# The second router's logits carried as eight columns beside the hidden state

### What does this kernel compute?

```python
    # second attention; x is the plain layer norm of h
    q, k, v = silu(x @ Wq), silu(x @ Wk), silu(x @ Wv)     # 12 heads of 16
    energy = jnp.einsum('bhnd,bhmd->bhnm', q, k) * decay   # causal, per head
    out = jnp.einsum('bhnm,bhmd->bhnd', energy, v)
    out = out * jax.nn.sigmoid(x @ Wg1 @ Wg2)
    out = _layernorm(out @ Wo, ln_w, ln_b)
...
    h = h + _L1_attn_ref(_layernorm(h, axis=-1), ...)
    h = h + _L1_ffn_ref(_layernorm(h, axis=-1), ...)
...
    # second expert layer; flat is the plain layer norm of h
    logits = flat @ router_w.T                             # 8 experts
    probs = jax.nn.softmax(logits, axis=-1)
    topk_probs, topk_idx = jax.lax.top_k(probs, 2)
```

### What does the change do?

The rows of `H`, `xn`, `wo`, `lnw` and `ao` grow from 192 to 200 columns. The eight further columns hold the router's product, which passes the same steps as the row: the input's share comes with the values' projection (`wqk2`, eight more columns) and is scaled by `input_logits`; the attention's share comes with the output's projection; `lnw` holds 1.0 for the scale and the bias's product. For that the router's weights are centred, multiplied with the layer norm's weight and multiplied with the transposed output weights (`woT`, a new load), by small matmuls beside the first routing and the first expert layer and behind it. The transposes of `xn`, the copies of them and the logits' matmuls go. VectorE's `input_logits` stands ahead of `weigh` in each step; the projection of the next tile waits for it, as it reads and rewrites that bank. GpSimd's `residual` waits for it too and moves into the step. The last row's normalisation moves to GpSimd, but for its eight columns.

```diff
             def transposed(b):
 
                 if b >= 1:
                     pe.wait_ge(batch_copied, b)
-                if b >= 4:
-                    pe.wait_ge(xn_last, b - 3)
-                    for c in range(2):
-                        last = tr(bank(XT_BANK, P, P, c * P), xn[:, b - 4, c * D2:c * D2 + P], ident)
-                if b < T:
-                    pe.wait_ge(xn_ready, T + HALF + b + 1)
-                    for c in range(2):
-                        last = tr(bank(XT_BANK, P, P, (2 + c) * P), xn[:, b, c * D2:c * D2 + P], ident)
+                pe.wait_ge(xn_ready, T + HALF + b + 1)
+                for c in range(2):
+                    last = tr(bank(XT_BANK, P, P, c * P), xn[:, b, c * D2:c * D2 + P], ident)
                 last.then_inc(batch_done, 1)
...
                     pe.wait_ge(gate_ready, t)
+                    pe.wait_ge(ext_ready, t)
...
-                            high = mm(bank(GV_BANK, P, D, V_0), xT[D2:P, t, c, :], wqk2[D2:P, c, V_0:W_END], c == 0, c == 2)
+                            high = mm(bank(GV_BANK, P, XW, V_0), xT[D2:P, t, c, :], wqk2[D2:P, c, V_0:W_END + E], c == 0, c == 2)
...
                     pe.wait_ge(attn_out, t)
-                if t >= 3:
-                    logits(t - 3)
...
-            filler(14, XT_BANK)
...
+            router_output()
+            filler(6, XT_BANK)
...
-            transposed(T + 2)
-            filler(2, SC_BANK + 3)
-            pe.wait_ge(attn_out, T)
-            logits(T - 3)
-            logits(T - 2)
-            filler(6, SC_BANK + 3)
-            transposed(T + 3)
-            logits(T - 1).then_inc(logit_done, 1)
+            filler(18, SC_BANK + 3)
...
             def residual(t):
 
-                pool.wait_ge(xn_ready, T + HALF + t + 1)
-                nc.gpsimd.tensor_tensor(H[:, t, :], H[:, t, :], lnw[:, 1, :], ALU.add).then_inc(res_ready, 1)
+                pool.wait_ge(ext_ready, t + 1)
+                nc.gpsimd.tensor_tensor(H_all[:, t, :], H_all[:, t, :], lnw[:, 1, :], ALU.add).then_inc(res_ready, 1)
...
+            def input_logits(t):
+
+                dve.wait_ge(gate_ready, t + 1)
+                v.tensor_scalar(H_all[:, t, D:XW], bank(GV_BANK, P, E, W_END), var_eps[:, 2, t:t + 1], rstd[:, 2, t:t + 1],
+                                ALU.mult, ALU.mult).then_inc(ext_ready, 1)
+
...
             for t in range(T):
+                input_logits(t)
                 weigh(t)
...
-            dve.wait_ge(xn_last, T - 1)
-            normalise(4, T - 1, T, sig=xn_last)
+            dve.wait_ge(rstd_ready[4], T)
+            did_(v.tensor_scalar(xn_all[:, T - 1, D:XW], H_all[:, T - 1, D:XW], mv[:, 4, T - 1, 0:1], rstd[:, 4, T - 1:T],
+                                 ALU.subtract, ALU.mult))
+            settle()
...
-                src = (bank(2, P, T * E), bank(OUT_BANK, P, T * E, 2 * P + D))[k].rearrange("p (t e) -> p t e", t=T)
...
+                src = bank(2, P, T * E).rearrange("p (t e) -> p t e", t=T) if k == 0 else xn_all[:, :, D:XW]
```

More of the change, by code:

```diff
@@ L62 @@
 WB = 4
-SPACE = 7680
+SPACE = 7424
 D2 = D // 3
 REGION = 7488
+XW = D + E
 Y3_BANKS = (1, 0, 7, 6)
@@ L171, in build @@
         tri16 = sb("tri16", [P, P], BF16)
-        H = sb("H", [P, T, D])
-        xn = sb("xn", [P, T, D])
+        H_all = sb("H", [P, T, XW])
+        xn_all = sb("xn", [P, T, XW])
+        H, xn = H_all[:, :, 0:D], xn_all[:, :, 0:D]
         xT = sb("xT", [P, T, 3, P])
@@ L258, in build @@
         bsr = sb("bsr", [P, E])
-        wr = sb("wr", [P, 2, E])
         lg = sb("lg", [P, T, E])
@@ L288, in build @@
         ohr = sb("ohr", [P, 2 * T, P], BF16)
-        wqk2 = sb("wqk2", [P, 3, W_END])
+        wqk2 = sb("wqk2", [P, 3, W_END + E])
+        wr_part = wqk2[D2:P, :, W_END:W_END + E]
+        lnT = sb("lnT", [P, 3, 2])
+        router = sb("router", [P, 3, 2, E])
         wg12 = sb("wg12", [16, 2, D])
-        wo = sb("wo", [P, 2, D])
-        lnw = sb("lnw", [P, 2, D])
+        wo = sb("wo", [P, 2, XW])
+        lnw = sb("lnw", [P, 2, XW])
         ls = sb("ls", [P, HEADS])
@@ L320, in build @@
         og = over3(2 * 2 * P).rearrange("p (u n) -> p u n", u=2)
-        ao = ys
+        woT = over3(3 * D).rearrange("p (c n) -> p c n", c=3)
+        ao = over1(2 * XW).rearrange("p (u n) -> p u n", u=2)
         ps = ctx.enter_context(nc.psum_tensor("ps", [P, 8, 512], F32))
@@ L372, in build @@
         level_copied = sem("tok_level_copied")
-        pe_z = sem("z_done")
-        z_copied = sem("z_copied")
         pe_h = sem("h_done")
@@ L416, in build @@
         pads_zeroed = sem("pads_zeroed")
-        wg_done = sem("wg_done")
         wg_ready = sem("wg_ready")
@@ L437, in build @@
         attn_out = sem("attn_out")
+        router_sum = sem("router_sum")
+        router_ready = sem("router_ready")
+        ext_ready = sem("ext_ready")
         final = sem("final")
@@ L493, in _ @@
             sp.dma_start(ws[:], a["ws"]).then_inc(rw_in, 16)
-            sp.dma_start(wr[:], a["wr"]).then_inc(rw_in, 16)
             sp.dma_start(b1a[:], a["b1a"]).then_inc(rw_in, 16)
@@ L507, in _ @@
             sp.dma_start(wo[:], a["wo"]).then_inc(lw_in, 16)
-            sp.dma_start(lnw[:, 0, :], a["lnw"].partition_broadcast(P)).then_inc(lw_in, 16)
-            sp.dma_start(lnw[:, 1, :], a["lnb"].partition_broadcast(P)).then_inc(lw_in, 16)
+            sp.dma_start(lnT[D2:P], a["lnT"]).then_inc(lw_in, 16)
+            sp.dma_start(lnw[:, 0, 0:D], a["lnw"].partition_broadcast(P)).then_inc(lw_in, 16)
+            sp.dma_start(lnw[:, 1, 0:D], a["lnb"].partition_broadcast(P)).then_inc(lw_in, 16)
             sp.dma_start(ls[:], a["ls"].partition_broadcast(P)).then_inc(lw_in, 16)
@@ L543, in _ @@
                     weights(s, s, None)
+                if k == 0:
+                    sp.dma_start(woT[D2:P], a["woT"]).then_inc(aw_in, 16)
                 with sp.Fori(0, (n - WB) // WB) as i:
@@ L610, in mlp @@
                         if j == 0:
-                            pool.wait_ge(lw_in, 128)
+                            pool.wait_ge(lw_in, 144)
                             pool.wait_ge(map_ready, 2 * k + 2)
@@ L641, in residual @@
             def residual(t):
-                pool.wait_ge(xn_ready, T + HALF + t + 1)
-                nc.gpsimd.tensor_tensor(H[:, t, :], H[:, t, :], lnw[:, 1, :], ALU.add).then_inc(res_ready, 1)
+                pool.wait_ge(ext_ready, t + 1)
+                nc.gpsimd.tensor_tensor(H_all[:, t, :], H_all[:, t, :], lnw[:, 1, :], ALU.add).then_inc(res_ready, 1)
             def norm_out(t):
                 root(4, t, 1, t + 1)
-                if t == T - 1:
-                    return
                 pool.wait_ge(rstd_ready[4], t + 1)
-                nc.gpsimd.tensor_scalar(xn[:, t, :], H[:, t, :], mv[:, 4, t, 0:1], rstd[:, 4, t:t + 1],
+                n = XW if t < T - 1 else D
+                nc.gpsimd.tensor_scalar(xn_all[:, t, 0:n], H_all[:, t, 0:n], mv[:, 4, t, 0:1], rstd[:, 4, t:t + 1],
                                         ALU.subtract, ALU.mult).then_inc(xn_last, 1)
@@ L663, in _ @@
             norm_in(1)
-            residual(0)
-            residual(1)
             norm_in(2)
-            residual(2)
+            pool.wait_ge(router_ready, 2)
             for t in range(T + 1):
@@ L674, in _ @@
                     norm_in(t + 3)
-                    residual(t + 3)
+                if t < T:
+                    residual(t)
                 if t >= 1:
@@ L741, in fused @@
             def fused(n, b, bk, part):
-                pe.wait_ge(level_copied, 4 + n)
-                pe.wait_ge(z_copied, b + 2 if n == 0 else IMAGES)
+                pe.wait_ge(level_copied, 4 + b + 2 if n == 0 else 4 + IMAGES + 1)
                 for i in (b, b + 1):
@@ L806, in _ @@
                 mm(ps[L1:L1 + L2, Z_BANKS[b], 0:D], y12t[:, IMAGES * L1 + b * L2:IMAGES * L1 + (b + 1) * L2],
-                   wft[:, 2 * D:3 * D]).then_inc(pe_z, 1)
+                   wft[:, 2 * D:3 * D]).then_inc(pe_y, 1)
                 filler(1, 0)
@@ L905, in pair_logits @@
                 return last
-            pe.wait_ge(rw_in, 64)
+            pe.wait_ge(rw_in, 48)
             pe.wait_ge(bnw_ready, 3)
@@ L950, in route @@
                 if k == 0:
-                    filler(18, 7)
+                    pe.wait_ge(lw_in, 144)
+                    for c in range(3):
+                        last = mm(bank(5, P, E), ones[D2:P, :], wr_part[:, c, :], c == 0, c == 2)
+                    last.then_inc(router_sum, 1)
+                    filler(17, 7)
                 else:
@@ L997, in down @@
                     pe.wait_ge(m["act"], s + 1)
+                    if k == 0 and not prior and bk == 6:
+                        pe.wait_ge(router_ready, 2)
                     if prior:
@@ L1010, in mlp @@
                 xt(0)
-                filler(4, 7)
+                filler(2 if k == 0 else 4, 7)
                 pe.wait_ge(map_ready, 2 * k + 2)
+                if k == 0:
```

(98 more changed lines are left out.)

### What did one profiled run look like?

The page is one execution under the profiler, slowest core; times in us unless marked ns, Lnnn a source line. Parts: engine busy times, 40 slices in busy tenths (PEclk is TensorE's granted clock), DMA queues, the critical chain, the costliest instruction groups (busy, mean ns, idle before and its releaser), DMA issues.

```text
span 334.2 us, 9147 instructions
## 1 busy us (share of the span) xinstructions
PE 296.7 (89%) x3374; PEld 240.8 (72%) x3374; DVE 191.3 (57%) x583; ACT 137.4 (41%) x310; POOL 138.5 (41%) x159
## 2 busy tenths in 40 slices
PE   8799999988969999999969999987879999999930
PEld 3784566776449999999658787765337999999920
DVE  5992545483843444442646887564666655555616
ACT  3122222343727666667243454330223544544400
POOL 4771100040294444322252566633035776665330
PEclk9999999999999999999999999999979999999985
DMA  6634999011178755510300000000017876666127
GB/s 193 129 113 135 420 402 308 3 36 61 25 232 239 263 168 193 190 68 26 107 2 2 12 14 14 15 22 16 14 62 225 249 202 202 207 193 194 63 70 250
DMA packets 23625, 44.60 MB, mean 133 GB/s; under 512 B 5045, under 2 KB 14425, under 8 KB 23593
## 3 DMA queue, kind: packets, MB, share of 16 engines
q1 hardware_dynamic: 16456, 34.06, 31.1%
q0 software_dynamic: 4208, 7.82, 8.6%
q10 hardware_dynamic: 2928, 2.29, 2.2%
HBM read 37.37 MB, written 6.79 MB: 132 GB/s over the span
## 4 chain that ended last, share of the span: by engine, by line
PE 70%; DVE 14%; DMA 7%; issue 4%; POOL 2%; ACT 2%; DVEq 1%; SPq 0%; ACTq 0%; POOLq 0%
PE ps L684 65%; PE ps L687 5%; DMA xg<-xn_rows,gid 2%; DMA w2a<-in_low 2%; DMA w_space<-in_w1a 1%; DMA w2a<-y_rows 1%; DVE ohr L1740 1%; DVE w2b L1475 1%; DVE w_space L1488 1%; POOL rstd L581 1%; DVE w2a L1482 1%; DMA y_rows<-ys,did 1%; POOL xn L652 1%; DVE stats L1639 1%; DVE H L1986 0%
## 5 line engine op out<-in xcount | busy, mean ns | idle before, releaser
L684 PE MATMUL ps<-xgT,w_space 64*128 64x128 f32 x1092 | 70.0, 276 | 2.2 <-DMA w_space<-in_w1a 1.2
L684 PEld LDWEIGHTS ps<-xgT,w_space 64*128 64x128 f32 x1092 | 65.4, 188 | 6.4 <-issue 3.8
L684 PE MATMUL ps<-w_space,hT 64*128 64x192 f32 x728 | 67.7, 328 | 0.3 <-DVE ys L1838 0.2
L684 PEld LDWEIGHTS ps<-w_space,hT 64*128 64x128 f32 x728 | 59.1, 188 | 0.8 <-issue 0.6
L614 POOL DMA_INDIRECT y_rows<-ys,did x37 | 36.4, 984 | 55.7 <-DVE ys L1838 55.7
L605 POOL DMA_INDIRECT xg<-xn_rows,gid x38 | 37.9, 998 | 39.8 <-DVE did L1767 27.7
L684 PE MATMUL ps<-ones 128*128 128x512 bf16 x154 | 40.8, 408 | 1.2 <-DVE ones L1459 1.2
L581 POOL TENSOR_TENSOR rstd<-var_eps,mhalf 128x1 f32<-128x1 f32 (+1 forms) x28 | 16.7, 596 | 50.7 <-DVE var_eps L1573 50.7
L1821 DVE COPY xgT<-ps 128x256 f32<-128x256 f32 x38 | 16.1, 424 | 29.8 <-PE ps L687 27.3
L1341 ACT ACTIVATE w_space<-w2b 128x768 f32 x23 | 19.4, 844 | 27.7 <-PE ps L684 19.6
L1328 ACT ACTIVATE hT<-ps,b1a 128x128 f32<-128x128 f32 x90 | 24.9, 378 | 11.4 <-PE ps L684 11.4
(11 more groups left out here) (214 smaller groups left out, 460.8 us busy)
## 6 DMA issues: line engine op xcount, KB each, us to landing
w_space<-in_w1b SPq DMA_DIRECT2D x23, 384.0 KB
w_space<-in_w1a SPq DMA_DIRECT2D x15, 576.0 KB, 3.9
w2a<-in_w2a SPq DMA_DIRECT2D x8, 576.0 KB, 7.9
w2b<-in_w2b SPq DMA_DIRECT2D x8, 384.0 KB, 12.1
xn_rows<-xn SPq DMA_DIRECT2D x16, 96.0 KB, 1.6
region<-bn_rows ACTq DMA_DIRECT2D x2, 384.0 KB, 4.6
b2a<-in_b2a SPq DMA_DIRECT2D x1, 768.0 KB, 14.7
y_rows<-ys SPq DMA_DIRECT2D x1, 768.0 KB, 11.5
```

Of the source, the lines that this page charges most:

```text
L684: return nc.tensor.matmul(o, l, r, start=start, stop=stop)
```

### How fast was the old version?

| What | Value |
|---|---|
| Median of 3 runs | 337.98 us (337.42 to 338.71) |
| The profiled execution's own time, its span | 336.19 us, 334.2 us |
| TensorE busy over the span | 296.7 us (89%) |
| VectorE, ScalarE, GpSimd busy over the span | 191.3, 137.4, 138.5 us |
| Chain that ended last, by engine | PE 70%, DVE 14%, DMA 7%, issue 4% |
| 175 to 205 us: TensorE, VectorE, GpSimd busy | 29.54, 24.93, 16.39 us |
| 205 to 229.6 us: TensorE, VectorE, GpSimd busy | 21.95, 14.62, 12.05 us |

### Did it help?

Faster: a run takes 1.5% less time than it did.

The changed kernel takes 333.72 us (331.92 to 334.31, 4 runs) against 338.35 us (337.42 to 340.19) for the kernel before on the same chip. The ratio is 0.9847, with a 95% interval of 0.9802 to 0.9892: faster by 4.6 us.

What follows compares the result with a forecast made beforehand. The prediction took TensorE to bound the second attention's eight steps, with a serial chain across engines behind the last. Its terms, 3.8 - 0.6 + 1.8 - 0.4 = 4.6 us gained, led to 333.3 us, range 331.2 to 335.6.

Steps and rivals of the forecast that it cites:

- TensorE bounds the steps, so what leaves it shortens them: Second attention, steps 2 to 7: removing logits matmuls, output transposes and their waits from TensorE saves 3.8 us.
- VectorE's new eight-column operation: Steps 0 to 3 of the second attention: it delays the next projection by 0.15 us, four times, 0.6 us.
- The tail loses 1.8 us: Behind the last step: normalise, transpose, copy and logits shrink to an eight-column normalisation and a settle, saving 1.8 us.
- The full last row's normalisation, now on GpSimd, hides: In the tail: it comes about 0.6 us later than before, but its gather comes 12 us afterwards.
- The small matmuls that centre the router's weights hide: Before the second attention: the centring sums stand where fillers stood, and VectorE has 2.24 us idle there.
- the wider rows and the new weight load cost up to 0.4 us: Eight more columns on rows of 192 cost under 0.2 us in all; the extra weight load may cost 0.2.
- The strongest way to the other side: VectorE and GpSimd join each step's path, 0.8 us a step, 6.4 us back, about 340 us; chance of slower 0.03.

Runs made afterwards that it cites:

- the second execution of the kernel before: The kernel before, unchanged, traced once more to compare with its first trace: one execution of 336.24 us.

### Why was the prediction right, and where a term was mis-sized?

The forecast was 333.3 us (331.2 to 335.6); 333.72 us was measured. (The forecast's gain of 4.6 us, taken off the 337.98 us then known for the kernel before, gives 333.4.) The main cause of the measured gain of 4.6 us is work and waits taken off the path of the second attention, in two parts. Putting the steps' old transposes, copies and logits back made the eight steps 3.2 us longer and the kernel 336.27 us: the steps took 56.48 us with that work and 53.29 us without, both with TensorE's clock full, which for the changed steps was so in the run with sixteen further fillers (matmuls whose results nothing reads). Putting the last tile's normalise, transpose, copy and product back made the tail 1.67 us longer and the kernel 335.79 us.

- **TensorE bounds the steps, so what leaves it shortens them: right, but 3.8 us was too much; it is 3.2 us.** Step by step the forecast had 0.2, 0.6, 0.65, 1.1, 0.85 and 0.4 us for steps 2 to 7. With the old work put back, against the changed steps at full clock, they measured 0.22, 0.56, 0.26, 1.09, 0.62 and 0.45. Steps 4 and 6 were mis-sized. In step 4 TensorE came early and then waited for VectorE, which had been hidden before: the projection of tile 3 waits 0.34 us for the gated values. For step 6 the forecast had 0.85 us, although the work it names, 0.4 us of logits and 0.22 us of transposes, adds up to 0.62. TensorE's stream there, from the start of the projection to the first value, was 216.91 to 220.07 us before and is 215.25 to 217.80 after, 0.61 us shorter; the records that went last 0.44 and 0.51 us, but overlap.

The wait in step 4, in the changed kernel's timeline:

```profile
200.88 0.27 DVE L1948 SCALAR_TENSOR_TENSOR region<-region,ps 64x128 f32<-64x128 f32 x1
...
201.08 0.27 DVE L1954 TENSOR_SCALAR H<-ps,var_eps,rstd 128x8 f32<-128x8 f32 x1
201.21 0.94 PE L689 MATMUL ps<-wo,region 128*128 128x200 f32 x4 [0.34 <-DVE region L1948]
```

- **VectorE's new eight-column operation costs 0.15 us in each of steps 0 to 3, 0.6 us in all: the sum is right.** With the old work put back beside it the steps take 56.48 us, against 55.84 before: 0.64 us for all that was added. In steps 0 and 1, 6.80 against 6.64 and 6.63, it is 0.16 and 0.17 us each.
- **The tail loses 1.8 us: right.** From the last projection to the first routing reduction it takes 4.72 us at full clock, against 6.50 before: 1.78 us. At the slow clock it is 5.48 against 7.23 (the second execution of the kernel before): 1.75 us.
- **The full last row's normalisation, now on GpSimd, hides: right.** In the changed kernel's trace it starts at 231.79 us, takes 1.02 us, and the first gather that needs its rows starts at 244.96.
- **The small matmuls that centre the router's weights hide, and the wider rows and the new weight load cost up to 0.4 us: no run shows this cost.** From the first routing to step 0 it takes 91.1 and 90.7 us before, and 90.7, 91.8, 90.6 and 91.7 us in the traces with the change, so any cost there is below the scatter. The last projection of 200 columns takes 0.91 us at full clock, the one of 192 columns 0.89.
- **The strongest way to the other side did not come.** In that case the new operation and the bias addition put VectorE and GpSimd on the path of each step, at 0.8 us a step; the added work cost 0.64 us in all eight.

At full clock the traces give 3.2 - 0.64 + 1.78 = 4.3 us for steps and tail; the medians give 4.6. That the forecast's own sum is 4.6 us as well is in part luck: the steps were put 0.6 us too high, the 0.4 us charged for the wider rows and the new load did not show, and there was no term for TensorE's clock. In the changed kernel's trace the clock was at half from 174 to 177 us, where step 0 took 8.35 us instead of 6.80, and from 225 to nearly 232 us, where step 7 took 6.86 us instead of 6.47 and the last projection 1.67 us instead of 0.91. There the 28 fillers behind that projection took 8.04 us instead of 6.21, so that the ranking started 0.8 us after its input. So this one trace shows steps only 0.6 us shorter than before (55.22 against 55.84 us) and a tail 1.0 us shorter (5.48 against 6.50). How much the clock took from the timed executions, of either kernel, no run shows. Sixteen further fillers in TensorE's pauses made the kernel 331.51 us, with the clock full in both places of its trace; the intervals of the two kernels overlap a little. Which executions fall to the slow clock stays open: without those fillers step 0 ran at full clock in two of three traces.

### What carries over to other kernels?

A small product behind a normalisation can ride as extra columns on matmuls that run anyway: it then follows the row through the same scale and sum, and the transposes, copies and waits that only served it go. Count what that frees from the starts of successive groups on the engine that bounds the step, not from the durations of overlapping records, and look which engine stands just behind it. Where the work that goes had filled the bounding engine's pauses, look at its clock after the change, in more than one trace.

### What did the runs show of the hardware?

- TensorE's clock fell where its pauses had been short. Ahead of the slow stretch at 174 us TensorE had waited only 0.79 us in the idle column; ahead of the one at 225 us, 1.78 us, up to 223.50. The pauses alone do not settle it: with the last tile's old path or the steps' old work put back, step 0 had the same wait of 0.79 us, the clock stayed at 1.00, and the step took 6.80 us instead of 8.35. The Trainium skill (TensorE: Matmul & The Clock Gate, "What's actually happening") has the clock at one of two levels, by how busy the engine has been. The trace agrees on the levels: four records of the last projection take 1.67 us at a granted clock of 0.50 and, in the run with the sixteen further fillers, 0.91 us at 1.00.
- Eight columns are not much cheaper on VectorE than two hundred. The last row's normalisation takes 0.29 us with 8 columns and 0.38 us with 200, and `input_logits` 0.27 us with 8. The Trainium skill (VectorE: DVE Perf Modes, "The TRN2 errata") says that an instruction that reads its operand from SBUF pays a fixed extra latency, which weighs most on small operands; the normalisation, which reads SBUF, agrees in its two numbers. The successor can start before such an operation ends, though: in step 0 the weighting starts 0.20 us after `input_logits`.

```profile
173.44 0.27 DVE L1954 TENSOR_SCALAR H<-ps,var_eps,rstd 128x8 f32<-128x8 f32 x1
173.64 0.67 DVE L1933 TENSOR_TENSOR w_space<-ps,region 128x512 f32<-128x512 f32 x1
173.86 3.11 PE L689 MATMUL ps<-xT,wqk 64*128 64x128 f32 x25 [0.79 <-DVE H L1954]
```
